# Scores whose two operands span all 128 rows, with a zero-padded copy of K for each head of a pair

## The chip, the cores and the metric

The kernel runs on one core of one Trainium2 chip. The metric is the device time of the whole program in microseconds; lower is better.

## What is computed

One layer of a gated cross-attention block with a routed feed-forward network, on 64 sequences of 128 tokens and 256 features:

```python
x = x + tanh(g_xattn) * attention(layernorm(x), ctx, ctx)      # 16 heads of 16
x = x + tanh(g_ffn) * experts(layernorm(x))

def attention(query, key, value):
    q, k = rope(query @ Wq.T + bq), rope(key @ Wk.T + bk)      # (64, 16, 128, 16)
    v = value @ Wv.T + bv
    out = softmax(q @ k.T * 16 ** -0.5) @ v
    return out @ Wo.T + bo

def experts(h):                                                # 16 experts, 64 tokens each per sequence
    probs = softmax((silu(h @ router_w1) @ router_w2).T)
    weights, index = top_k(probs, 64)
    weights = weights / weights.sum(-1)
    picked = h[index]
    y = (silu(picked @ w1) * (picked @ w2)) @ w3
    return scatter_add(index, y * weights)
```

## The kernel before

Every number is carried as a high and a low part in half precision, so a product is three matmuls (high by high, high by low, low by high; `three_pass`, whose matmuls all carry the line L45). The attention goes tile by tile, a tile being one sequence of 128 tokens; the experts go unit by unit, a unit being one expert with the 64 picked tokens of 8 sequences, that is 512 rows, and each unit has four chunks f = 0..3.

The program has two stages. In the first, tiles 0 to 15 go through attention alone (a loop over t from FIRST = -5 to START = 16). In the second, 128 units run; two units go with one further tile, whose attention steps are written between the chunks of the units by hand, at fixed places s = 0..7. Each engine's order is written out; engines meet by semaphores alone. Input loads, weight loads and the DMA transposes all stand in one queue, SP's, and the scattered additions to the output in POOL's.

The chunk on TensorE is `up_gate` (6 matmuls of 512 columns, shown as bank<-X,W), `up_value` (6 more) and `down` of the unit before (12 of 256 columns, bank<-W,U), then `gather` (bank<-pick,H). Behind them ACT takes the tanh of the gate (`gate_tanh`, into sg), DVE makes the gate (`gate`, in sg) and the product with the value (`gated`, into u32, shown as u), ACT rounds that to its high part (`u_high`) and POOL forms the low part (`u_low`).

Attention scores: `qk_high` (ACT) and `qk_low` (POOL) lay Q and K out in QS and KS, a head having four slots of 16: Q as high, high, low, 0 and K as high, low, high, 0, so that one product over 64 rows holds the three passes. SP turns each by one DMA transpose (`turn_qk`) into QT and KT, where two heads, a pair, share the 128 rows. `scores(n, c)` makes the four matmuls of a quarter of the heads, each from the 64 rows of one head:

```python
part = slice(64 * (c % 2), 64 * (c % 2) + 64)
mm = pe.matmul(dst[...], QT[part, n % 2, pair, :], KT[part, n % 2, pair, :], ...)     # L752
```

`project_out(n)` opens with a matmul that adds the bias from 32 rows (L835), of which bias_row holds something other than zero in two. The other matmuls have 128 rows. In the profile a matmul's rows and columns stand as "64*128", and the loads of the stationary operand are a row of their own, PEld.

Of the kernel before, what the change touches and what calls it, by code (L numbers as in the profile page):

```python
# [6 lines left out]
F16 = mybir.dt.float16  # L7
BF16 = mybir.dt.bfloat16
U32 = mybir.dt.uint32
ALU = mybir.AluOpType  # L10
# [22 lines left out]
def need(engine, semaphore, value):  # L33

    if isinstance(value, int) and value <= 0:
        return
    engine.wait_ge(semaphore, value)  # L37
# [12 lines left out]
def flamingo_kernel(nc, io):  # L50
# [14 lines left out]
    with ctx:  # L65
        def sb(name, shape, dt=F32):
            return ctx.enter_context(nc.sbuf_tensor(name, shape, dt))
# [4 lines left out]
        def sem(name):  # L72
            return ctx.enter_context(nc.semaphore(name))
# [49 lines left out]
        rot_a = sb("rot_a", [P, 2 * D])  # L123
        rot_b = sb("rot_b", [P, 2 * D])
        QS = sb("QS", [P, HEADS, 4, HD], F16)
        KS = sb("KS", [P, HEADS, 4, HD], F16)
        QT = sb("QT", [P, 2, PAIRS, P], F16)
        KT = sb("KT", [P, 2, PAIRS, P], F16)
        V = sb("V", [P, 3, 2, HEADS, HD + 1], F16)
        mn = sb("mn", [P, 2, 4])  # L130
        Pr = sb("Pr", [P, 2, 4, P])
# [37 lines left out]
        split = [nc.dram_tensor(f"w{i + 1}_split", [E, P, 2, D * F // P], F16).ap() for i in range(3)]  # L169
        pick = sb("pick", [P, 2, TILES, QE, 2, TOP], F16)  # L170
        sg = sb("sg", [P, 2, NT])
        u32 = sb("u32", [P, 2, NT])
        U = sb("U", [P, 2, 2, FC, NT], F16)
        Y = sb("Y", [P, TILES, D])
        slots = sb("slots", [P, 2, TILES, 2])
        slot_row = sb("slot_row", [P, 2, TILES], U32)

        banks = [bank(f"bank{b}") for b in range(8)]
        small, M_ps = banks[2], banks[3]
# [18 lines left out]
        def o_cols(n):  # L198
            return vo_bank[:, D:2 * D] if n + 2 < START else M_ps[:, 0:D]
# [38 lines left out]
        s_qk_hi = sem("qk_hi")  # L238
        s_qk_lo = sem("qk_lo")
        s_qT_in = sem("qT_in")  # L240
        s_kT_in = sem("kT_in")
        s_att_hi = sem("att_hi")
        s_att_lo = sem("att_lo")
        s_attT_in = sem("attT_in")
# [112 lines left out]
        def _(sp):  # L357
# [86 lines left out]
            def turn_qk(n):  # L444
                if has(n):
                    sp.wait_ge(s_qk_lo, n + 1)
                    need(sp, s_scores, 4 * (n - 1))
                    need(sp, s_qT_in, 16 * n)
                    need(sp, s_kT_in, 16 * n)
                    sp.dma_start_transpose(QT[:, n % 2, :, :], QS[:, :, :, :].rearrange("p h s d -> p (h s d)")  # L450
                                           ).then_inc(s_qT_in, 16)
                    sp.dma_start_transpose(KT[:, n % 2, :, :], KS[:, :, :, :].rearrange("p h s d -> p (h s d)")
                                           ).then_inc(s_kT_in, 16)

            for t in range(FIRST, START):
                load_ctx(t + 4)
# [41 lines left out]
        @block.gpsimd  # L498
        def _(pool):
            pool.memset(QS[:, :, :, :], 0.0).then_inc(s_zero_set, 1)  # L500
            pool.memset(KS[:, :, :, :], 0.0).then_inc(s_zero_set, 1)
            pool.memset(sixteen[:, :], ATT_UP).then_inc(s_zero_set, 1)
            pool.memset(V[:, :, HI, :, HD:HD + 1], 1.0).then_inc(s_v_ones, 1)
            pool.memset(V[:, :, LO, :, HD:HD + 1], 0.0).then_inc(s_v_ones, 1)
# [109 lines left out]
            def qk_low(n):  # L614
                if has(n):
                    pool.wait_ge(s_qk_hi, n + 1)
                    pool.wait_ge(s_rot, n + 1)
                    pool.tensor_tensor(QS[:, :, 2, :], rot_a[:, 0:D].rearrange("p (h d) -> p h d", d=HD),
                                       QS[:, :, 0, :], ALU.subtract)
                    pool.tensor_tensor(KS[:, :, 1, :], rot_a[:, D:2 * D].rearrange("p (h d) -> p h d", d=HD),  # L620
                                       KS[:, :, 0, :], ALU.subtract).then_inc(s_qk_lo, 1)

            def u_low(u, f):
                pool.wait_ge(s_u_hi, 4 * u + f + 1)
                pool.tensor_tensor(U[:, u % 2, LO, f, :], u32[:, f % 2, :], U[:, u % 2, HI, f, :],  # L625
                                   ALU.subtract).then_inc(s_u_lo, 1)

            def add_rows(u, t):
# [58 lines left out]
        def _(pe):  # L687
# [52 lines left out]
            def scores(n, c):  # L740
                if not has(n):
                    return
                g = 4 * n + c
                if c == 0:
                    pe.wait_ge(s_qT_in, 16 * (n + 1))
                    pe.wait_ge(s_kT_in, 16 * (n + 1))
                need(pe, s_exp_done, g - 1 if n < START else g)
                dst = S_bank(n, c)
                part = slice(64 * (c % 2), 64 * (c % 2) + 64)
                for j in range(4):  # L750
                    pair = 4 * (c // 2) + j
                    mm = pe.matmul(dst[:, P * j:P * (j + 1)], QT[part, n % 2, pair, :],  # L752
                                   KT[part, n % 2, pair, :], start=True, stop=True)
                mm.then_inc(s_scores, 1)

            def turn_p(n, c):
# [67 lines left out]
            def project_out(n):  # L824
                if not has(n):
                    return
                pe.wait_ge(s_attT_in, 16 * (n + 1))
                if n + 2 < START:
                    need(pe, s_x1_done, n)
                    need(pe, s_v_lo, upto(n + 3))  # L830
                else:
                    m_free(n + 2, "o")
                if n == 0:
                    pe.wait_ge(s_bias_set, 1)
                pe.matmul(o_cols(n), sixteen[0:32, :], bias_row[0:32, :], start=True, stop=False,  # L835
                          skip_group_check=True)
                three_pass(pe, o_cols(n), lambda a, k: attT[:, a, k, :],
                           lambda b, k: WT4[:, 3, b, k, :], range(K), first=False).then_inc(s_o_done, 1)
# [196 lines left out]
        def _(act):  # L1035
# [68 lines left out]
            def qk_high(n):  # L1104
                if has(n):
                    act.wait_ge(s_rot, n + 1)
                    need(act, s_qT_in, 16 * n)
                    need(act, s_kT_in, 16 * n)
                    q, k = [rot_a[:, D * i:D * (i + 1)].rearrange("p (h o d) -> p h o d", o=1, d=HD).broadcast_to(
                        [P, HEADS, 2, HD]) for i in range(2)]  # L1110
                    high(QS[:, :, 0:2, :], q)
                    high(KS[:, :, 0:3:2, :], k).then_inc(s_qk_hi, 1)

            def v_high(n):
                if has(n):
# [29 lines left out]
            def u_high(u, f):  # L1145
                act.wait_ge(s_u_done, 4 * u + f + 1)
                need(act, s_y_ps, 4 * (u - 1))
                high(U[:, u % 2, HI, f, :], u32[:, f % 2, :]).then_inc(s_u_hi, 1)

            def rows_of(u):  # L1150
                act.wait_ge(s_sel_sb, u + 1)
# [2 lines left out]
            def gate_tanh(u, f):  # L1154
                n = 4 * u + f
                act.wait_ge(s_g_ps, n + 1)
                need(act, s_u_done, n - 1)
                act.activation(sg[:, f % 2, :], G_ps[:, :], ACT.Tanh, scale=0.5 / W_UP).then_inc(s_th_done, 1)  # L1158

            for t in range(FIRST, START):  # L1160
# [79 lines left out]
        def _(dve):  # L1240
# [227 lines left out]
            def gated(u, f):  # L1468
                n = 4 * u + f
                dve.wait_ge(s_v_ps, n + 1)  # L1470
                dve.wait_ge(s_gate_done, n + 1)
                need(dve, s_u_hi, n - 1)
                need(dve, s_u_lo, n - 1)
                dve.scalar_tensor_tensor(out=u32[:, f % 2, :], in0=V_ps[:, :], scalar=0.5 / (W_UP * W_UP),  # L1474
                                         in1=sg[:, f % 2, :], op0=ALU.mult, op1=ALU.mult).then_inc(s_u_done, 1)

            for t in range(FIRST, START):
# [155 lines left out]
```

## Time and profile before

| | us |
|---|---|
| three runs | 2794.32, 2795.28, 2798.87 (median 2795.28) |
| the profiled execution | 2795.73 |
| its span, first to last instruction | 2793.9 |
| PE busy in the span | 2707.6 (97%) |
| POOL busy | 2038.0 (73%) |
| DVE busy | 1801.1 (64%) |
| ACT busy | 1563.2 (56%) |
| SP's DMA queue, share of the 16 DMA engines' span | 40.4% |

Busy time of PE adds up matmuls by their modelled ends, which overlap the next one's start, so a short pause between two matmuls doesn't show there as idle time. It shows in the starts: in the timeline, the start of a row less the start of the row before is what the row before took of the engine. A window of the profile is counted from the start of the span. The first stage ends, and the first chunk of the units starts, at about 240 us; the last scores are made at about 2230 us.

### The profile page before, as it was taken

To read this page: it belongs to the slowest core of one execution; us is meant where nothing else is said; L and a number is where in the kernel's file an instruction comes from. 1 tells how busy PE (TensorE), PEld (TensorE's weight loads), DVE (VectorE), ACT (ScalarE), POOL (GpSimd) and SP (SyncE) were. 2 spreads that over 40 slices of the span, in tenths; PEclk is the share of its full clock that TensorE was granted. 3 is DMA by queue.
4 is the path that set the end of the run, shared out by engine and by line. 5 is a ranking of instruction groups with operands and counts; after the bars stand their busy time and mean duration, and the time that the engine had idled before them with its cause. 6 is when DMAs were issued, how large, how long until landed. Compare 5 with 4: busy or idle time off the path is not lost. (4 is left out here: it accounts for less than half of the span.)

```text
span 2793.9 us, 62658 instructions
## 1 busy us (share of the span) xinstructions
PE 2707.6 (97%) x21424; PEld 1776.6 (64%) x21424; DVE 1801.1 (64%) x3629; ACT 1563.2 (56%) x3546; POOL 2038.0 (73%) x1994
## 2 busy tenths in 40 slices
PE   5888999999999999999999999999999999999997
PEld 3665666666666666666666666666666666666664
DVE  4797888866676666766666666766667555545543
ACT  4887666655555555555555555555555544444442
POOL 5786787877777777777777777787777766666666
PEclk7899999999999999999999999999999999999999
DMA  4655887765665665665655665665655655555554
GB/s 112 139 126 145 196 221 197 182 152 118 147 133 119 148 132 119 149 131 119 149 129 118 147 133 120 150 130 119 150 125 114 139 133 124 123 130 138 124 123 87
DMA packets 391097, 383.55 MB, mean 137 GB/s; under 512 B 224896, under 2 KB 333440, under 8 KB 390784
## 3 DMA queue, kind: packets, MB, share of 16 engines
q1 hardware_dynamic: 317056, 312.40, 40.4%
q0 software_dynamic: 73728, 67.14, 19.7%
q8 instruction: 176, 2.88, 0.4%
q14 instruction: 137, 1.12, 0.1%
HBM read 228.43 MB, written 100.66 MB: 118 GB/s over the span
## 5 line engine op out<-in xcount | busy, mean ns | idle before, releaser
L45 PE MATMUL bank<-X,W 128*128 128x512 f16 x6144 | 1458.1, 380 | 1.9 <-ACT X L1037 1.5
L636 POOL DMA_INDIRECT out_dram<-Y,slot_row x512 | 805.3, 1573 | 196.6 <-DVE Y L1450 107.8
L625 POOL TENSOR_TENSOR U<-u,U 128x512 f16<-128x512 f32 x512 | 613.4, 1198 | 455.4 <-ACT U L1037 453.4
L45 PEld LDWEIGHTS bank<-X,W 128*128 128x128 f16 x6144 | 575.3, 98 | 565.6 <-DVE u L1474 3.1
L45 PE MATMUL bank<-W,U 128*128 128x256 f16 x6144 | 754.2, 273 | 2.3 <-DVE Y L1450 1.7
L1465 DVE SCALAR_TENSOR_TENSOR sg<-sg,bank 128x512 f32<-128x512 f32 x512 | 351.4, 686 | 512.0 <-ACT sg L1158 511.7
L45 PEld LDWEIGHTS bank<-W,U 128*128 128x128 f16 x6144 | 594.5, 98 | 109.4 <-DVE Y L1450 2.6
L1037 ACT ACTIVATE U<-u 128x512 f16<-128x512 f32 x512 | 323.0, 631 | 582.3 <-DVE u L1474 581.7
L1158 ACT ACTIVATE sg<-bank 128x512 f32<-128x512 f32 x512 | 305.3, 596 | 296.7 <-PE bank L45 295.3
L1037 ACT ACTIVATE X<-bank 128x512 f16<-128x512 f32 (+1 forms) x513 | 302.2, 595 | 263.8 <-PE bank L890 255.7
L1450 DVE TENSOR_SCALAR Y<-bank,slots 128x256 f32<-128x256 f32 x512 | 246.0, 480 | 310.6 <-PE bank L45 308.4
L1474 DVE SCALAR_TENSOR_TENSOR u<-bank,sg 128x512 f32<-128x512 f32 x512 | 349.7, 683 | 15.8 <-DVE sg L1465 0.5
L1073 ACT ACTIVATE Pr<-bank,mn 128x128 f32<-128x128 f32 x1024 | 291.5, 374 | 12.7 <-DVE mn L1284 12.1
L890 PE MATMUL bank<-pick,H 128*128 128x256 f16 x1024 | 195.0, 273 | 6.9 <-DVE pick L1439 5.5
L1284 DVE TENSOR_REDUCE mn<-bank 128x4 f32<-128x512 f32 x256 | 174.4, 681 | 5.6 <-PE bank L752 5.5
L45 PE MATMUL bank<-WT,xT 128*128 128x256 f16 x1152 | 153.5, 281 | 24.3 <-DVE xT L1317 10.9
L1291 DVE TENSOR_TENSOR PT<-bank,PT 128x512 f16<-128x512 f32 x256 | 173.1, 676 | 2.8 <-ACT PT L1037 1.3
L763 PE MATMUL bank<-ident,Pr 128*128 128x128 f32 x1024 | 160.2, 280 | 0.9 <-ACT Pr L1073 0.9
L1037 ACT ACTIVATE PT<-bank 128x512 f16<-128x512 f32 x256 | 153.0, 598 | 2.3 <-PE bank L763 2.0
L45 PEld LDWEIGHTS bank<-V,PT 128*128 128x128 f16 x3072 | 110.9, 96 | 53.8 <-DVE PT L1291 15.8
L45 PEld LDWEIGHTS bank<-WT,xT 128*128 128x128 f16 x1152 | 109.3, 100 | 54.1 <-DVE V L1242 12.0
L1439 DVE TENSOR_TENSOR pick<-POS,iota 128x512 f16<-128x512 f16 x128 | 135.0, 1056 | 0.0
(123 smaller groups left out, 2614.1 us busy)
## 6 DMA issues: line engine op xcount, KB each, us to landing
W<-w_split SPq DMA_DIRECT2D x336, 512.0 KB, 5.5
w_raw<-in_w_dram SPq DMA_DIRECT2D x48, 512.0 KB, 5.1
w_split<-W SPq DMA_DIRECT2D x48, 512.0 KB, 3.2
x_in<-in_x_dram SPq DMA_DIRECT2D x64, 128.0 KB, 2.3
c_in<-in_ctx_dram SPq DMA_DIRECT2D x64, 128.0 KB
x_res<-in_x_dram SPq DMA_DIRECT2D x64, 128.0 KB
out_dram<-x SPq DMA_DIRECT2D x64, 128.0 KB
out_dram<-Y,slot_row POOLq DMA_INDIRECT x512, 5.0
```

Of the source, the lines that this page charges most:

```text
L45: mm = eng.matmul(out, stationary(a, k), moving(b, k), start=(first and n == 0), stop=(last and n == len(todo) - 1), skip_group_check=True)
L625: pool.tensor_tensor(U[:, u % 2, LO, f, :], u32[:, f % 2, :], U[:, u % 2, HI, f, :], ALU.subtract).then_inc(s_u_lo, 1)
L636: pool.indirect_dma_start(out=out_rows, out_offset=bass.IndirectOffsetOnAxis(ap=slot_row[:, u % 2, t:t + 1], axis=0), in_=Y[:, t, :], in_o ...
L890: mm = pe.matmul(dst[:, 256 * k:256 * (k + 1)], H[:, n % RING, half, k * P:(k + 1) * P], pick[:, q % 2, b // 2, :, b % 2, :], start=True, ...
L1037: return act.activation(out, in_, ACT.Copy, scale=scale)
L1073: a = act.activation(Pr[:, c % 2, h, :], S_bank(n, c)[:, h * P:(h + 1) * P], ACT.Exp, bias=mn[:, c % 2, h:h + 1], scale=-1.0)
L1158: act.activation(sg[:, f % 2, :], G_ps[:, :], ACT.Tanh, scale=0.5 / W_UP).then_inc(s_th_done, 1)
L1284: dve.tensor_reduce(mn[:, c % 2, :], S_bank(n, c)[:, :].rearrange("p (h k) -> p h k", h=4), AX_X, ALU.min).then_inc(s_min_done, 1)
L1291: dve.tensor_tensor(PT[:, c % 2, LO, :, :], PT_bank(n, c)[:, :].rearrange("p (h q) -> p h q", h=4), PT[:, c % 2, HI, :, :], ALU.subtract). ...
L1450: dve.tensor_scalar(Y[:, t, :], Y_ps[:, 0:D], slots[:, u % 2, t, 0:1], None, ALU.mult).then_inc(s_y_sb, 1)
L1465: dve.scalar_tensor_tensor(out=sg[:, f % 2, :], in0=sg[:, f % 2, :], scalar=1.0, in1=G_ps[:, :], op0=ALU.add, op1=ALU.mult).then_inc(s_gat ...
L1474: dve.scalar_tensor_tensor(out=u32[:, f % 2, :], in0=V_ps[:, :], scalar=0.5 / (W_UP * W_UP), in1=sg[:, f % 2, :], op0=ALU.mult, op1=ALU.mu ...
```

## The change

KS becomes two copies, one for the even heads of the pairs and one for the odd ones. In each, a pair has 128 columns, of which 64 hold its own head and the other 64 stay at the zero that POOL's memset put there (`K_own` is the view of the written parts, `K_wide` the view that is turned). SP turns the two copies by two DMA transposes into KT, which has one more index for them; each transpose has its semaphore. A score's matmul takes all 128 rows of QT (both heads of the pair) and all 128 rows of KT's copy for the head that is wanted; the other head's rows meet zeros. The bias's matmul reads 128 rows of sixteen and bias_row.

To make room, the buffer u32 goes: `gated` writes its product over the gate in sg. So `gate_tanh(u, f)`, which writes the same half of sg, waits until the high and low parts of the chunk two before are made, where before `gated` waited for them. ACT writes K's high part in two instructions, one for each of its slots, where it was one.

```diff
@@ -123,9 +123,9 @@
         rot_a = sb("rot_a", [P, 2 * D])
         rot_b = sb("rot_b", [P, 2 * D])
         QS = sb("QS", [P, HEADS, 4, HD], F16)
-        KS = sb("KS", [P, HEADS, 4, HD], F16)
+        KS = sb("KS", [P, 2, PAIRS * P + 64], F16)
         QT = sb("QT", [P, 2, PAIRS, P], F16)
-        KT = sb("KT", [P, 2, PAIRS, P], F16)
+        KT = sb("KT", [P, 2, 2, PAIRS, P], F16)
         V = sb("V", [P, 3, 2, HEADS, HD + 1], F16)
         mn = sb("mn", [P, 2, 4])
         Pr = sb("Pr", [P, 2, 4, P])
@@ -169,11 +169,14 @@
         split = [nc.dram_tensor(f"w{i + 1}_split", [E, P, 2, D * F // P], F16).ap() for i in range(3)]
         pick = sb("pick", [P, 2, TILES, QE, 2, TOP], F16)
         sg = sb("sg", [P, 2, NT])
-        u32 = sb("u32", [P, 2, NT])
         U = sb("U", [P, 2, 2, FC, NT], F16)
         Y = sb("Y", [P, TILES, D])
         slots = sb("slots", [P, 2, TILES, 2])
         slot_row = sb("slot_row", [P, 2, TILES], U32)
+
+        K_own = KS[:, :, 0:PAIRS * P].rearrange("p e (a x) -> p e a x", x=P)[:, :, :, 0:64].rearrange(
+            "p e a (s d) -> p e a s d", d=HD)
+        K_wide = KS[:, :, :].rearrange("p e x -> p (e x)")[:, 0:HEADS * P].rearrange("p (e x) -> p e x", e=2)
 
         banks = [bank(f"bank{b}") for b in range(8)]
         small, M_ps = banks[2], banks[3]
@@ -238,7 +241,7 @@
         s_qk_hi = sem("qk_hi")
         s_qk_lo = sem("qk_lo")
         s_qT_in = sem("qT_in")
-        s_kT_in = sem("kT_in")
+        s_kT_in = [sem(f"kT{e}_in") for e in range(2)]
         s_att_hi = sem("att_hi")
         s_att_lo = sem("att_lo")
         s_attT_in = sem("attT_in")
@@ -446,11 +449,12 @@
                     sp.wait_ge(s_qk_lo, n + 1)
                     need(sp, s_scores, 4 * (n - 1))
                     need(sp, s_qT_in, 16 * n)
-                    need(sp, s_kT_in, 16 * n)
+                    for e in range(2):
+                        need(sp, s_kT_in[e], 16 * n)
                     sp.dma_start_transpose(QT[:, n % 2, :, :], QS[:, :, :, :].rearrange("p h s d -> p (h s d)")
                                            ).then_inc(s_qT_in, 16)
-                    sp.dma_start_transpose(KT[:, n % 2, :, :], KS[:, :, :, :].rearrange("p h s d -> p (h s d)")
-                                           ).then_inc(s_kT_in, 16)
+                    for e in range(2):
+                        sp.dma_start_transpose(KT[:, n % 2, e, :, :], K_wide[:, e, :]).then_inc(s_kT_in[e], 16)
 
             for t in range(FIRST, START):
                 load_ctx(t + 4)
@@ -498,7 +502,7 @@
         @block.gpsimd
         def _(pool):
             pool.memset(QS[:, :, :, :], 0.0).then_inc(s_zero_set, 1)
-            pool.memset(KS[:, :, :, :], 0.0).then_inc(s_zero_set, 1)
+            pool.memset(KS[:, :, :], 0.0).then_inc(s_zero_set, 1)
             pool.memset(sixteen[:, :], ATT_UP).then_inc(s_zero_set, 1)
             pool.memset(V[:, :, HI, :, HD:HD + 1], 1.0).then_inc(s_v_ones, 1)
             pool.memset(V[:, :, LO, :, HD:HD + 1], 0.0).then_inc(s_v_ones, 1)
@@ -617,12 +621,13 @@
                     pool.wait_ge(s_rot, n + 1)
                     pool.tensor_tensor(QS[:, :, 2, :], rot_a[:, 0:D].rearrange("p (h d) -> p h d", d=HD),
                                        QS[:, :, 0, :], ALU.subtract)
-                    pool.tensor_tensor(KS[:, :, 1, :], rot_a[:, D:2 * D].rearrange("p (h d) -> p h d", d=HD),
-                                       KS[:, :, 0, :], ALU.subtract).then_inc(s_qk_lo, 1)
+                    pool.tensor_tensor(K_own[:, :, :, 1, :],
+                                       rot_a[:, D:2 * D].rearrange("p (a e d) -> p e a d", e=2, d=HD),
+                                       K_own[:, :, :, 0, :], ALU.subtract).then_inc(s_qk_lo, 1)
 
             def u_low(u, f):
                 pool.wait_ge(s_u_hi, 4 * u + f + 1)
-                pool.tensor_tensor(U[:, u % 2, LO, f, :], u32[:, f % 2, :], U[:, u % 2, HI, f, :],
+                pool.tensor_tensor(U[:, u % 2, LO, f, :], sg[:, f % 2, :], U[:, u % 2, HI, f, :],
                                    ALU.subtract).then_inc(s_u_lo, 1)
 
             def add_rows(u, t):
@@ -743,14 +748,14 @@
                 g = 4 * n + c
                 if c == 0:
                     pe.wait_ge(s_qT_in, 16 * (n + 1))
-                    pe.wait_ge(s_kT_in, 16 * (n + 1))
+                if c < 2:
+                    pe.wait_ge(s_kT_in[c], 16 * (n + 1))
                 need(pe, s_exp_done, g - 1 if n < START else g)
                 dst = S_bank(n, c)
-                part = slice(64 * (c % 2), 64 * (c % 2) + 64)
                 for j in range(4):
                     pair = 4 * (c // 2) + j
-                    mm = pe.matmul(dst[:, P * j:P * (j + 1)], QT[part, n % 2, pair, :],
-                                   KT[part, n % 2, pair, :], start=True, stop=True)
+                    mm = pe.matmul(dst[:, P * j:P * (j + 1)], QT[:, n % 2, pair, :],
+                                   KT[:, n % 2, c % 2, pair, :], start=True, stop=True)
                 mm.then_inc(s_scores, 1)
 
             def turn_p(n, c):
@@ -832,7 +837,7 @@
                     m_free(n + 2, "o")
                 if n == 0:
                     pe.wait_ge(s_bias_set, 1)
-                pe.matmul(o_cols(n), sixteen[0:32, :], bias_row[0:32, :], start=True, stop=False,
+                pe.matmul(o_cols(n), sixteen[:, :], bias_row[:, :], start=True, stop=False,
                           skip_group_check=True)
                 three_pass(pe, o_cols(n), lambda a, k: attT[:, a, k, :],
                            lambda b, k: WT4[:, 3, b, k, :], range(K), first=False).then_inc(s_o_done, 1)
@@ -1105,11 +1110,14 @@
                 if has(n):
                     act.wait_ge(s_rot, n + 1)
                     need(act, s_qT_in, 16 * n)
-                    need(act, s_kT_in, 16 * n)
-                    q, k = [rot_a[:, D * i:D * (i + 1)].rearrange("p (h o d) -> p h o d", o=1, d=HD).broadcast_to(
-                        [P, HEADS, 2, HD]) for i in range(2)]
-                    high(QS[:, :, 0:2, :], q)
-                    high(KS[:, :, 0:3:2, :], k).then_inc(s_qk_hi, 1)
+                    for e in range(2):
+                        need(act, s_kT_in[e], 16 * n)
+                    q = rot_a[:, 0:D].rearrange("p (h o d) -> p h o d", o=1, d=HD)
+                    k = rot_a[:, D:2 * D].rearrange("p (a e d) -> p e a d", e=2, d=HD)
+                    high(QS[:, :, 0:2, :], q.broadcast_to([P, HEADS, 2, HD]))
+                    for slot in (0, 2):
+                        a = high(K_own[:, :, :, slot, :], k)
+                    a.then_inc(s_qk_hi, 1)
 
             def v_high(n):
                 if has(n):
@@ -1145,7 +1153,7 @@
             def u_high(u, f):
                 act.wait_ge(s_u_done, 4 * u + f + 1)
                 need(act, s_y_ps, 4 * (u - 1))
-                high(U[:, u % 2, HI, f, :], u32[:, f % 2, :]).then_inc(s_u_hi, 1)
+                high(U[:, u % 2, HI, f, :], sg[:, f % 2, :]).then_inc(s_u_hi, 1)
 
             def rows_of(u):
                 act.wait_ge(s_sel_sb, u + 1)
@@ -1154,7 +1162,8 @@
             def gate_tanh(u, f):
                 n = 4 * u + f
                 act.wait_ge(s_g_ps, n + 1)
-                need(act, s_u_done, n - 1)
+                need(act, s_u_hi, n - 1)
+                need(act, s_u_lo, n - 1)
                 act.activation(sg[:, f % 2, :], G_ps[:, :], ACT.Tanh, scale=0.5 / W_UP).then_inc(s_th_done, 1)
 
             for t in range(FIRST, START):
@@ -1469,9 +1478,7 @@
                 n = 4 * u + f
                 dve.wait_ge(s_v_ps, n + 1)
                 dve.wait_ge(s_gate_done, n + 1)
-                need(dve, s_u_hi, n - 1)
-                need(dve, s_u_lo, n - 1)
-                dve.scalar_tensor_tensor(out=u32[:, f % 2, :], in0=V_ps[:, :], scalar=0.5 / (W_UP * W_UP),
+                dve.scalar_tensor_tensor(out=sg[:, f % 2, :], in0=V_ps[:, :], scalar=0.5 / (W_UP * W_UP),
                                          in1=sg[:, f % 2, :], op0=ALU.mult, op1=ALU.mult).then_inc(s_u_done, 1)
 
             for t in range(FIRST, START):
```

On SP's queue, one iteration of the second stage (units from 16 on); QT, KT, attT and hT are what the transposes write, W<-w_split are the expert weights. Before:

```order
L442 DMA x_in<-in_x_dram 128x256 [waits x_in_done,xn_ready]
L450 DMA_TRANSPOSE QT<-QS 128x8x128 [waits qT_in,kT_in,scores,qk_lo]
L452 DMA_TRANSPOSE KT<-KS 128x8x128
L390 DMA W<-w_split 128x2048 [waits y_ps]
L390 DMA W<-w_split 128x2048 [waits g_ps]
```

With the change:

```order
L445 DMA x_in<-in_x_dram 128x256 [waits x_in_done,xn_ready]
L454 DMA_TRANSPOSE QT<-QS 128x8x128 [waits kT0_in,qT_in,kT1_in,scores,qk_lo]
L457 DMA_TRANSPOSE KT<-KS 128x8x128 x2
L393 DMA W<-w_split 128x2048 [waits y_ps]
L393 DMA W<-w_split 128x2048 [waits g_ps]
```

There is one transpose more of the same size in front of the weights, and nothing else moves on the queue.

On ACT, at the place s = 5 of the second stage, from one tanh of the gate to the next. Before:

```order
L1158 ACTIVATE sg<-bank 128x512 [waits u_done,g_ps]
L1037 ACTIVATE PT<-bank 128x512 [waits pv,p_T]
L1101 ACTIVATE xn<-x_in,ln_shift,ln_rs 128x256 [waits xT_ps,x_in_done,ln1_shift]
L1037 ACTIVATE QS<-rot_a 128x16x32 [waits kT_in,qT_in,rot]
L1037 ACTIVATE KS<-rot_a 128x32x16
L1037 ACTIVATE U<-u 128x512 [waits y_ps,u_done]
```

With the change:

```order
L1167 ACTIVATE sg<-bank 128x512 [waits u_lo,u_hi,g_ps]
L1042 ACTIVATE PT<-bank 128x512 [waits pv,p_T]
L1106 ACTIVATE xn<-x_in,ln_shift,ln_rs 128x256 [waits xT_ps,x_in_done,ln1_shift]
L1042 ACTIVATE QS<-rot_a 128x16x32 [waits kT0_in,kT1_in,qT_in,rot]
L1042 ACTIVATE KS<-rot_a 128x2x8x16 x2
L1042 ACTIVATE U<-sg 128x512 [waits y_ps,u_done]
```

K's instruction of 512 elements a partition has become two of 256, and the tanh waits for POOL's low part (u_lo). TensorE's order is the same before and after.

## Rows read from the trace of the kernel before

**Rows 1.** Stretches: us, PE, PEld, DVE, ACT, POOL busy, PEclk, DMA share, GB/s.
```profile
45.00:240.50 195.50, 161.75 (x1870) 123.11 (x1868) 155.27 (x364) 159.40 (x463) 140.47 (x219) 0.89 0.57 119
240.50:2240.00 1999.50, 1990.34 (x15911) 1306.36 (x15910) 1350.65 (x2693) 1163.27 (x2644) 1510.22 (x1451) 1.00 0.63 143
```
**Rows 2.** Waits of PE from 240.5 us to the end: total, times, longest.
```profile
PE bank L890 <- DVE pick L1439: 3.9, 5, 1.2
PE bank L45 <- ACT r_z L1065: 3.5, 12, 0.4
```
**Rows 3.** Timeline of PE: start us, us, instruction (rows x columns).
```profile
1508.83 0.45 PE L45 MATMUL bank<-V,PT 128*128 128x17 f16 x12
1509.22 0.28 PE L835 MATMUL bank<-bias_row,sixteen 32*128 32x256 f16 x1
1509.43 0.83 PE L45 MATMUL bank<-WT,attT 128*128 128x256 f16 x6
...
1512.06 1.46 PE L45 MATMUL bank<-X,W 128*128 128x512 f16 x6
1513.45 0.39 PE L752 MATMUL bank<-KT,QT 64*128 64x128 f16 x4
1513.78 1.47 PE L45 MATMUL bank<-X,W 128*128 128x512 f16 x6
1515.08 1.47 PE L45 MATMUL bank<-WT,xT 128*128 128x256 f16 x12
1516.39 1.47 PE L45 MATMUL bank<-W,U 128*128 128x256 f16 x12
...
1525.98 0.50 PE L45 MATMUL bank<-hT,rw 128*128 128x128 f16 x6
1526.31 1.47 PE L45 MATMUL bank<-W,U 128*128 128x256 f16 x12
...
1530.43 0.45 PE L45 MATMUL bank<-V,PT 128*128 128x17 f16 x12
1530.74 0.82 PE L45 MATMUL bank<-WT,xT 128*128 128x256 f16 x6
```
**Rows 4.** Timeline of the weight loads around the scores of rows 3.
```profile
1513.45 0.22 PEld L752 LDWEIGHTS bank<-KT,QT 64*128 64x128 f16 x4 [0.42 <-issue]
...
1514.87 0.42 PEld L45 LDWEIGHTS bank<-WT,xT 128*128 128x128 f16 x3
```
**Rows 5.** Groups of PE's instructions from 240.5 us on: count | busy, mean ns.
```profile
L752 PE MATMUL bank<-KT,QT 64*128 64x128 f16 x764 | 75.3, 219 | 0.0
...
L835 PE MATMUL bank<-bias_row,sixteen 32*128 32x256 f16 x50 | 13.9, 278 | 0.5 <-ACT t_e L1125 0.5
```
**Rows 6.** A group of weight loads, whole span: count | busy, mean ns.
```profile
L45 PEld LDWEIGHTS bank<-hT,rw 128*128 128x128 f16 x384 | 26.1, 98 | 21.1 <-DMA hT<-H 7.4 <-issue 1.1
```
**Rows 7.** Timeline of ACT in the first stage.
```profile
144.12 0.62 ACT L1037 ACTIVATE KS<-rot_a 128x512 f16<-128x512 f32 x1
144.64 1.13 ACT L1073 ACTIVATE Pr<-bank,mn 128x128 f32<-128x128 f32 x4
145.64 0.41 ACT L1037 ACTIVATE V<-bank 128x256 f16<-128x256 f32 x1
145.90 0.63 ACT L1037 ACTIVATE PT<-bank 128x512 f16<-128x512 f32 x1
```
**Rows 8.** Timeline of SP's queue: start us, us of issuing.
```profile
80.71 1.33 SPq L452 DMA_TRANSPOSE KT<-KS  x1
```
**Rows 9.** Timeline of PE in the first stage.
```profile
92.91 0.82 PE L45 MATMUL bank<-hT,rw 128*128 128x128 f16 x6 [7.34 <-DMA hT<-H]
...
146.56 0.83 PE L45 MATMUL bank<-WT,xT 128*128 128x256 f16 x6 [0.76 <-DVE V L1242]
```
**Rows 10.** Timeline of POOL, the latest low part of a chunk.
```profile
503.21 2.14 POOL L625 TENSOR_TENSOR U<-u,U 128x512 f16<-128x512 f32 x1
```
**Rows 11.** Timeline of ACT, the tanh two chunks after the one in rows 10.
```profile
506.90 0.60 ACT L1158 ACTIVATE sg<-bank 128x512 f32<-128x512 f32 x1 [0.70 <-PE bank L45]
```

## The prediction

> **What bounds the kernel now.** I read the stretches first. From 240.5 to 2240 us, where attention and experts run together, PE is busy 1990 of 1999.5 us at a granted clock of 1.00 (the 2.4 GHz level), while POOL has 1510, DVE 1351 and ACT 1163 [rows 1]. The list of PE's waits confirms it: from 240.5 us to the end the largest are 3.9 us for the picks and 3.5 us for ACT's r_z [rows 2]. So in the second stage the time is the length of PE's own stream, and a change there is worth what it adds to or takes from that stream. In the first stage no engine stands out: PE 162, ACT 159, DVE 155 and POOL 140 of 195.5 us [rows 1].
>
> Busy time can't show a pause inside the stream, since a matmul's row reaches over the start of the next; starts can. In the timeline six matmuls of 512 columns take 1515.08 - 1513.78 = 1.30 us to the next start when the experts or a projection follow, but 1513.45 - 1512.06 = 1.39 us when scores follow [rows 3]: 0.09 us are lost on the way into the scores. The four scores then take 1513.78 - 1513.45 = 0.33 us. Six matmuls of the same 128 columns on 128 rows (hT) take 1526.31 - 1525.98 = 0.33 us, 0.055 each, so four would take 0.22; the other 0.11 us is lost inside and on the way out. The bias's matmul shows the same: twelve matmuls of 17 columns take 0.31 us before a projection (1530.43 to 1530.74) but 0.39 before the bias (1508.83 to 1509.22), and the bias itself takes 0.21 (to 1509.43), where 256 columns on 128 rows take 1.31 / 12 = 0.11 (1515.08 to 1516.39) [rows 3]. The weight loads say why. The load for the 1515.08 matmul starts at 1514.87, under the matmul before it; the first load of the scores starts at 1513.45, with their first matmul, after 0.42 us in which the load side waited for nothing that shows [rows 4]. It isn't fetched ahead where the count of rows changes. Nothing else is alike in scores and bias: one has 128 columns and a wait, the other 256 columns, and elsewhere such matmuls run without a pause.
>
> **The change part by part.**
>
> *Scores and bias on 128 rows.* Each group of four scores should lose 0.09 + 0.11 = 0.20 us, each bias 0.08 + 0.10 = 0.18 us. From 240.5 us on there are 764 / 4 = 191 groups and 50 biases [rows 5]: 191 x 0.20 + 50 x 0.18 = 38.2 + 9.0 = 47.2 us off a stream that nothing else holds up. Bounds: nothing, if the pause hangs on something other than rows; 47.2 if it goes wholly.
>
> *What eats part of it.* Where PE waits for another engine, starting earlier only lengthens the wait. The seventeen waits for picks and r_z [rows 2] could each take back one group's 0.20 us, so 0 to 3.4 us. I take the middle, 1.7.
>
> *The first stage.* Its 65 groups and 14 biases carry 65 x 0.20 + 14 x 0.18 = 15.5 us of the same pauses, but PE waits there in every tile, as for DVE's V at 146.56 (0.76 us) [rows 9], so most of this becomes a longer wait. Between 0 and 15.5 us I take 2, near the low end, because ACT and DVE are almost as full as PE [rows 1].
>
> *ACT's K in two instructions.* One of 512 elements holds ACT for 144.64 - 144.12 = 0.52 us; one of 256, V's high part, for 145.90 - 145.64 = 0.26 [rows 7]. Two give 0.52, or up to some 0.64 if each pays a larger fixed cost. So 0 to 0.12 us a tile. In the second stage ACT's idle 836 us [rows 1] covers it. In the first stage it stands in front of the exps and V, which the next tile's chain needs; 14 tiles x 0.12 = 1.7 us, and I take that end. POOL's low part of K keeps its 256 elements; its strides change, which no row prices; POOL's idle 489 us [rows 1] covers it in the second stage, and in the first it adds to the way to the transposes, priced with them.
>
> *A third transpose.* It holds SP's queue for 1.33 us [rows 8] in every tile, ahead of the weights, c_in and hT. In the second stage PE waits for no weight and no transpose at all [rows 2], so 0, with a DMA share of 0.63 [rows 1] as cover. In the first stage hT stands closer: once PE waits 7.34 us for it [rows 9], behind transposes and the experts' weights, and that wait grows by the 1.3 us. In the other tiles the queue pauses for POOL before each turn of Q and K and can catch up: 0 up to 14 x 1.33 = 18.6 us if it can't, and I take 1.3 in all, since no other wait for hT shows among PE's long ones. The copy for the odd heads is only needed a quarter of a tile after the even one, which its own semaphore allows.
>
> *No u32.* `gate_tanh` now waits for POOL's low part of two chunks earlier; behind it on ACT are the chunk's exps and high parts, and the gate on DVE waits for it. The closest case that I found: POOL ends at 503.21 + 2.14 = 505.35 and the tanh starts at 506.90 [rows 10, 11], 1.55 us later. It would cost from the point where POOL is 1.6 us later; nothing makes POOL later, so 0.
>
> *POOL's longer memset* lies in the first microseconds under the input loads: 0.
>
> Sum: -47.2 + 1.7 - 2.0 + 1.7 + 1.3 = -44.5 us. Against the profiled execution's 2795.73 that is 2751.2; the median of the runs is 0.45 us lower, so I say 2750.8.
>
> **The rivals.** (a) *The first stage gains too*: its pauses lie on the chain through V and the exps. For it: PE is its fullest engine. Against: its waits in each tile. With 10 to 15 us more, 2736 to 2741.
>
> (b) *SP's queue falls behind in the first stage*: hT late by 1.33 us in 14 tiles, 18.6 us less the 1.3 counted: 2768. Against: the queue waits for POOL once a tile.
>
> (c) *Only one side of the pause goes*, for instance if the matmul after the scores still pays: 191 x 0.09 + 50 x 0.08 = 21.2 us in place of 47.2, so 2777. Against: on both sides the neighbour has 128 rows, and the change makes all three alike.
>
> (d) *The pause stays*, because it hangs on the scores' operands rather than their rows: 2795.3 + 1.7 + 1.3 = 2798. Against: the bias, with other operands, shows it.
>
> (e) *The other side, slower*: loads for 128 rows can't run under a matmul that uses the same rows, so each score would stand 0.098 us for its load [rows 6] and then 0.055: four take 0.61 in place of 0.33 + 0.09, 0.19 more, 191 x 0.19 = 36 us, 2831. It decides if the load of a score starts only after the score before. Against: hT's six loads of 98 ns on 128 rows fit six matmuls in 0.33 us [rows 3, 6], which they couldn't one after the other. The Trainium skill has such a rule, in "TensorE: Matmul & The Clock Gate", section "Part 3: Packing small matmuls — row/col tiling": loads overlap with matmuls in flight only when the row group differs. It speaks against this change, and by it the time would be that 2831. By that rule hT's matmuls couldn't stand as they do, so the trace disagrees with it here and I go by the rows.
>
> **How the numbers follow.** My forecast, the pause gone and the first stage about level, gets 0.78, with a range of its own of 2742 to 2760: from a first stage that gives back 8 us more than I counted to one that loses 8 more. (a) 0.07, (b) 0.05, (c) 0.04, (d) 0.03, (e) 0.03. From 2739 to 2764 lies the forecast with a part of (a) and nothing of the rest; it holds a little over 8 in 10. A measurement of this kernel tells a change from none at about 0.2%, 5.6 us. Faster by more: the forecast, (a), (b) and (c), 0.94; within: (d), 0.03; slower: (e), 0.03.
>
> **What would show it.** Right: in the timeline the six matmuls of 512 columns before scores take 1.30 us, the four scores 0.22, the bias 0.11, and the first load of the scores starts under the matmul before. The second stage, 240.5 to 2240, comes out some 45 us shorter; PE's waits there stay under 15 us in all; KT's transposes number 128 and no wait names them; no tanh waits for POOL's U. Wrong: scores that still take 0.33 us (d), or 0.6 (e); a longer first stage with PE waiting for hT in most tiles (b); tanh rows that name POOL.

## The result and the profile after

The changed kernel takes 2755.11 us in the median of five runs (2751.86 to 2758.16), the kernel before 2795.28 in five (2792.96 to 2798.87). The ratio is 0.9859, with a 95% interval of 0.9848 to 0.987: 39 us less (36 to 42). The forecast was 2750.8 us, within 2739 to 2764. The profiled execution took 2751.86 us with a span of 2750.1, against 2795.73 and 2793.9.

The stretches of [rows 1] after the change; columns are us, busy time of PE, PEld, DVE, ACT and POOL, PEclk, DMA share and GB/s:

```profile
45.00:240.50 195.50, 147.75 (x1865) 124.43 (x1864) 154.07 (x362) 160.47 (x479) 139.91 (x217) 0.92 0.69 142
240.50:2240.00 1999.50, 1986.81 (x16224) 1344.97 (x16223) 1383.60 (x2743) 1177.47 (x2728) 1537.56 (x1479) 1.00 0.68 153
```

In the second stage PE is still full, at the same clock, but in the same 1999.5 us it now gets through 16224 matmuls where it was 15911. In the first stage PE is less busy than before (148 us for 162), at a granted clock of 0.92 for 0.89, and the DMA engines more (0.69 for 0.57).

The timeline of PE where the places of [rows 3] now stand (start, us, instruction):

```profile
1482.64 0.45 PE L45 MATMUL bank<-V,PT 128*128 128x17 f16 x12
1482.95 0.27 PE L840 MATMUL bank<-bias_row,sixteen 128*128 128x256 f16 x1
1483.06 0.82 PE L45 MATMUL bank<-WT,attT 128*128 128x256 f16 x6
...
1485.67 1.46 PE L45 MATMUL bank<-X,W 128*128 128x512 f16 x6
1486.97 0.39 PE L757 MATMUL bank<-KT,QT 128*128 128x128 f16 x4
1487.19 1.46 PE L45 MATMUL bank<-X,W 128*128 128x512 f16 x6
1488.48 1.47 PE L45 MATMUL bank<-WT,xT 128*128 128x256 f16 x12
```

Read the differences of the starts. The six matmuls ahead of the scores take 1486.97 - 1485.67 = 1.30 us, close to the six behind them (1488.48 - 1487.19 = 1.29); the four scores take 0.22; the twelve ahead of the bias 0.31; the bias 0.11. Each is the figure that was forecast. The busy column alone would have hidden it: the scores' row reads 0.39 us before and after. For comparison below, the gather's two matmuls of 256 columns take 1485.67 - 1485.45 = 0.22 us in the changed kernel:

```profile
1485.45 0.38 PE L895 MATMUL bank<-pick,H 128*128 128x256 f16 x2
```

The weight loads at the same place, answering to [rows 4]:

```profile
1485.57 1.07 PEld L45 LDWEIGHTS bank<-X,W 128*128 128x128 f16 x6
1486.75 0.43 PEld L757 LDWEIGHTS bank<-KT,QT 128*128 128x128 f16 x4
1487.14 1.02 PEld L45 LDWEIGHTS bank<-X,W 128*128 128x128 f16 x6
```

The first load of the scores starts at 1486.75, 0.22 us ahead of its matmul and under the one before; the load side no longer stands still.

PE's waits in the first stage (45 to 240.5 us; total, times, longest), after the change and then before it:

```profile
PE bank L45 <- DVE PT L1300: 14.9, 22, 1.8
PE bank L45 <- DVE V L1251: 13.1, 12, 2.1
PE bank L45 <- DMA hT<-H: 11.1, 4, 6.8
```
```profile
PE bank L45 <- DVE PT L1291: 10.1, 16, 2.2
PE bank L45 <- DVE V L1242: 9.9, 12, 1.6
PE bank L45 <- DMA hT<-H: 7.3, 1, 7.3
```

PE waits longer for its three largest suppliers here, and for hT four times, where before it waited once.

### The profile page after: what moved, and what is told of

The parts are those of the page before. It is cut to its first block and busy times, and to the rows that moved or that the text cites. A ratio compares the mean times of both kernels' runs of the same rounds, so it can differ in the third digit from the quotient of the medians.

```text
span 2750.1 us, 62403 instructions
## 1 busy us (share of the span) xinstructions
PE 2647.4 (96%) x21424; PEld 1788.7 (65%) x21424; DVE 1809.1 (66%) x3629; ACT 1559.4 (57%) x3610; POOL 2036.8 (74%) x1994
## 5 line engine op out<-in xcount | busy, mean ns | idle before, releaser
L630 POOL TENSOR_TENSOR U<-sg,U 128x512 f16<-128x512 f32 x512 | 615.4, 1202 | 440.9 <-ACT U L1042 440.2
L45 PEld LDWEIGHTS bank<-X,W 128*128 128x128 f16 x6144 | 582.3, 98 | 548.1 <-DVE sg L1481 4.7
L1042 ACT ACTIVATE U<-sg 128x512 f16<-128x512 f32 x512 | 323.1, 631 | 599.8 <-DVE sg L1481 599.3
L1481 DVE SCALAR_TENSOR_TENSOR sg<-bank,sg 128x512 f32<-128x512 f32 x512 | 350.0, 684 | 17.4
```

What stands on the lines that cost most here:

```text
L45: mm = eng.matmul(out, stationary(a, k), moving(b, k), start=(first and n == 0), stop=(last and n == len(todo) - 1), skip_group_check=True)
L630: pool.tensor_tensor(U[:, u % 2, LO, f, :], sg[:, f % 2, :], U[:, u % 2, HI, f, :], ALU.subtract).then_inc(s_u_lo, 1)
L1042: return act.activation(out, in_, ACT.Copy, scale=scale)
L1481: dve.scalar_tensor_tensor(out=sg[:, f % 2, :], in0=V_ps[:, :], scalar=0.5 / (W_UP * W_UP), in1=sg[:, f % 2, :], op0=ALU.mult, op1=ALU.mul ...
```

## The experiments

All are compared with the kernel before on the same chip. Each has five to eleven runs, experiments 4 and 10 have four.

**1. The bias alone.** The kernel before with

```diff
-                pe.matmul(o_cols(n), sixteen[0:32, :], bias_row[0:32, :], start=True, stop=False,
+                pe.matmul(o_cols(n), sixteen[:, :], bias_row[:, :], start=True, stop=False,
```

Expected: 

> The kernel before with one edit: the bias's matmul reads 128 rows. If the pause hangs on a change of the number of rows between neighbouring matmuls (theory), each of the 50 biases after 240 us loses 0.18 us: 9.0 us, up to 11.5 with the first stage, so 2784 to 2786 us against 2795; the row of the bias takes 0.11 us in the timeline. If it hangs on the scores' operands or on K's new layout (rival), nothing: 2795.

Measured: 2783.19 us against 2793.4, ratio 0.9958 (0.9944 to 0.9971), 12 us less (8 to 16), where 9 to 11.5 were expected. The bias in this run's timeline:

```profile
1501.82 0.45 PE L45 MATMUL bank<-V,PT 128*128 128x17 f16 x12
1502.12 0.27 PE L835 MATMUL bank<-bias_row,sixteen 128*128 128x256 f16 x1
1502.23 0.82 PE L45 MATMUL bank<-WT,attT 128*128 128x256 f16 x6
...
1504.85 1.46 PE L45 MATMUL bank<-X,W 128*128 128x512 f16 x6
1506.24 0.39 PE L752 MATMUL bank<-KT,QT 64*128 64x128 f16 x4
1506.56 1.47 PE L45 MATMUL bank<-X,W 128*128 128x512 f16 x6
```

The bias takes 0.11 us and the twelve ahead of it 0.30, while the scores, left on 64 rows, keep their 1.39 and 0.32. Here, between matmuls on 128 rows, a matmul that adds 96 rows of zeros takes less than one that leaves them out (0.11 us against 0.21 [rows 3]).

**2. The buffer alone.** The kernel before with the product in sg and the moved wait:

```diff
-                dve.scalar_tensor_tensor(out=u32[:, f % 2, :], in0=V_ps[:, :], scalar=0.5 / (W_UP * W_UP),
+                dve.scalar_tensor_tensor(out=sg[:, f % 2, :], in0=V_ps[:, :], scalar=0.5 / (W_UP * W_UP),
...
-                need(act, s_u_done, n - 1)
+                need(act, s_u_hi, n - 1)
+                need(act, s_u_lo, n - 1)
```

Expected: 

> The kernel before with one edit: the product is written over the gate in sg, and the tanh waits for the low part. Theory: no cost and no gain, 2795 within 3 us, and no tanh that waits for POOL. Rival (the place of the buffers or the moved wait matters): a part of the 40 us shows here, or a loss of more than 5.

Measured: 2793.57 against 2793.4 us, ratio 0.9999 (0.999 to 1.0008): nothing. But the tanh does wait, in ACT's list of waits over the whole span:

```profile
ACT sg L1158 <- POOL U L624: 4.7, 6, 1.2
```

Six tanhs of 512 wait, up to 1.2 us. The time shows that such a wait was covered; that it would not occur was wrong.

**3. The rows back.** The changed kernel with only the matmuls' rows as before:

```diff
+                part = slice(64 * (c % 2), 64 * (c % 2) + 64)
...
-                    mm = pe.matmul(dst[:, P * j:P * (j + 1)], QT[:, n % 2, pair, :],
-                                   KT[:, n % 2, c % 2, pair, :], start=True, stop=True)
+                    mm = pe.matmul(dst[:, P * j:P * (j + 1)], QT[part, n % 2, pair, :],
+                                   KT[part, n % 2, c % 2, pair, :], start=True, stop=True)
...
-                pe.matmul(o_cols(n), sixteen[:, :], bias_row[:, :], start=True, stop=False,
+                pe.matmul(o_cols(n), sixteen[0:32, :], bias_row[0:32, :], start=True, stop=False,
```

Expected: 

> The changed kernel with only the matmuls' rows as before: scores on the 64 rows of one head, bias on 32 rows; K's two copies, both transposes, ACT's two instructions and sg stay. Theory: the pauses come back whole, 47 us in the second stage, and what the other parts cost stands beside them: 2795 plus 0 to 5, so 2795 to 2800. Rival (the gain is in the layout, the semaphores or the buffers): it stays near 2755.

Measured: 2804.83 against 2793.4 us, ratio 1.0036 (1.0022 to 1.005). The whole gain is gone, and what remains, the data movement, costs 10 us (6 to 14), where 0 to 5 were expected. The first chunk of the units tells in which stage. Its row in this run, and in the changed kernel:

```profile
246.66 3.68 PE L45 MATMUL bank<-X,W 128*128 128x512 f16 x9 [1.49 <-ACT X L1043]
```
```profile
236.98 3.36 PE L45 MATMUL bank<-X,W 128*128 128x512 f16 x8 [1.49 <-ACT X L1042]
```

Before it is at 237.69. So with the data movement alone the first stage is 9.0 us longer, and with the rows it is 9.7 shorter again. These are single executions, and the first stage differs by a microsecond or two between them (238.42 in another one of the changed kernel). In the second stage, from the start of the first chunk to that of the last, the kernel before takes 2769.59 - 237.69 = 2531.9 us, this run 2778.95 - 246.66 = 2532.3 and the changed kernel 2725.88 - 236.98 = 2488.9: the data movement costs 0.4 there and the rows bring 43.4.

**4. A pause where there was none.** The changed kernel with the gather's two matmuls on half the rows, so that it leaves half the tokens out of what is picked; the instructions and their order stay:

```diff
-                    mm = pe.matmul(dst[:, 256 * k:256 * (k + 1)], H[:, n % RING, half, k * P:(k + 1) * P],
-                                   pick[:, q % 2, b // 2, :, b % 2, :], start=True, stop=True)
+                    mm = pe.matmul(dst[:, 256 * k:256 * (k + 1)], H[0:64, n % RING, half, k * P:(k + 1) * P],
+                                   pick[0:64, q % 2, b // 2, :, b % 2, :], start=True, stop=True)
```

Expected: 

> The changed kernel with other matmuls made short: the gather's two matmuls (256 columns) use rows 0 to 63 of 128, so half the tokens are left out of what is picked. Theory: each of the 496 gathers after 240 us gets a pause on both sides as the bias had, 0.18 to 0.19 us: 89 to 94 us more, 2844 to 2849 against 2755, and 64 rows by themselves cost nothing (the second matmul still 0.11 us after the first). Rival (the scores and the bias are special): no change, 2755; matmuls of half the rows might even be quicker.

Measured: 2849.46 us, 94.4 more than the changed kernel; ratio to the kernel before 1.0198 (1.0182 to 1.0213). From first to last chunk it takes 2823.64 - 240.11 = 2583.5 us, 94.6 more than the changed kernel, 0.191 for each of 496 gathers. In the timeline:

```profile
1512.72 1.46 PE L45 MATMUL bank<-X,W 128*128 128x512 f16 x6
1514.11 0.39 PE L895 MATMUL bank<-pick,H 64*128 64x256 f16 x2
1514.43 1.48 PE L45 MATMUL bank<-W,U 128*128 128x256 f16 x12
```

The six matmuls ahead take 1.39 us, the scores' old figure, and the gather 0.32 where it took 0.22 with 128 rows. Other operands, another width and another place give the same pause, so the pause is nothing special to the scores.

**5. The third transpose alone.** The sg kernel of experiment 2 with K turned a second time into a buffer that nothing reads; the next turn on SP's queue and ACT's next K wait for it too:

```diff
+                    sp.dma_start_transpose(KT2[:, :, :], KS[:, :, :, :].rearrange("p h s d -> p (h s d)")
+                                           ).then_inc(s_kT2_in, 16)
```

Expected: 

> The kernel before, with the product in sg to make room, and K turned a second time into a buffer that nothing reads; the next turn and ACT's K wait for it. The rows-back run costs 9 us more than before, all in the first stage. Theory (the queue: the third transpose delays what stands behind it, hT above all): 6 to 9 us over before, first chunk at 244 to 247 us against 237.7. Rival (ACT's two instructions, or POOL's strides): under 2 us.

Measured: 2801.32 against 2793.36 us, ratio 1.0025 (1.0016 to 1.0034): 7 us. The profiled execution is the quickest of the eleven, and its first chunk, at 240.46 where 244 to 247 was expected, shows only 2.8 us of it; where the rest lies can't be read from it. PE's waits in the first stage show one place, hT, late four times as in the changed kernel:

```profile
PE bank L45 <- DMA hT<-H: 12.5, 4, 7.8
```

**6. ACT's two instructions alone.** The kernel before with

```diff
-                    high(KS[:, :, 0:3:2, :], k).then_inc(s_qk_hi, 1)
+                    for slot in (0, 2):
+                        a = high(KS[:, :, slot, :], rot_a[:, D:2 * D].rearrange("p (h d) -> p h d", d=HD))
+                    a.then_inc(s_qk_hi, 1)
```

Expected: 

> The kernel before, with K's high part written by two instructions on ACT, one for each slot. Theory (the queue makes the first stage longer): 0 to 2 us. Rival (ACT is what the first stage lacks): 5 us or more, first chunk at 243 us or later.

Measured: 2796.32 against 2793.36 us, ratio 1.0011 (1.0002 to 1.002): 3 us (0.6 to 5.6), the first chunk at 239.72. That lies between the two expectations (0 to 2, and 5 or more), and the interval reaches into both. With experiment 5 this makes 10 us, the cost that experiment 3 found for both together, so the account has no need for POOL's strides or the longer memset, though intervals this wide leave room for some microseconds of either.

**7. The second copy later in the queue.** The changed kernel; in the first stage the odd heads' transpose stands behind hT:

```diff
                 turn_h(t - 3)
+                if t > FIRST:
+                    turn_k1(t + 1)
                 load_res(t - 1)
...
-                turn_qk(t + 2)
+                turn_qk(t + 2, (0,) if t + 1 < START else (0, 1))
```

Expected: 

> The changed kernel with one move in the first stage: the second of K's two transposes goes behind c_in and hT of the next tile in the queue, where it still lands ahead of the scores that read it. Theory (the queue): 4 to 8 us less than the changed kernel, 2747 to 2751, with PE's waits for hT back near 7 us. Rival (ACT or POOL): 2755 within 2.

Measured: 2772.15 us, ratio 0.9912 (0.9899 to 0.9926): by the ratios 15 us slower than the changed kernel, where 4 to 8 faster was expected; the first chunk is at 257.16. PE's wait for hT is back to one of 6.1 us, as expected, but its wait for V has grown to 33.5. PE's list in the first stage, ACT's, and one of ACT's waits in its timeline:

```profile
PE bank L45 <- DVE V L1257: 33.5, 16, 4.8
PE bank L45 <- DMA hT<-H: 6.1, 1, 6.1
```
```profile
ACT QS L1048 <- DMA KT<-KS: 23.4, 8, 8.4
```
```profile
145.43 0.63 ACT L1048 ACTIVATE QS<-rot_a 128x512 f16<-128x512 f32 x1 [3.83 <-DMA KT<-KS]
145.97 0.70 ACT L1048 ACTIVATE KS<-rot_a 128x256 f16<-128x256 f32 x2
146.58 1.12 ACT L1084 ACTIVATE Pr<-bank,mn 128x128 f32<-128x128 f32 x4
```

ACT must not write the next tile's K into KS until the last transpose of this one has landed, and the exps stand behind it on ACT. That the odd copy is read late on PE doesn't help while its source is wanted early. In the changed kernel the same wait exists: 1.4 us in the first stage from 45 us on, and 6.0 with one of 4.6 us before that. The kernel before has none.

```profile
ACT QS L1042 <- DMA KT<-KS: 6.0, 5, 4.6
```

**8 and 9. Two KS.** To free ACT from that wait, the odd tiles of the first stage get a second KS in the half of X that is idle until the units run; experiment 9 adds the late transpose of experiment 7; 10 is the changed kernel again.

```diff
+        KS_two = flat16[:, 8192:8192 + KS_size].rearrange("p (e x) -> p e x", e=2)
...
-                        need(act, s_kT_in[e], 16 * n)
+                        need(act, s_kT_in[e], 16 * (n - 1 if n <= START else n))
```

Expected of 8: 

> The changed kernel with a second KS for the odd tiles of the first stage (in the half of X that is free until the units run), so that ACT writes the next K without waiting until the third transpose of the last one has landed. ACT's waits for KT come to 1.4 us in the changed kernel, and 23.4 us in the run with the late second copy. Theory (both the wait for the landing and hT's place in the queue cost, the second more): 1 to 3 us less than the changed kernel, first chunk at 234 to 236 us against 237.0. Rival (the landing hardly matters): the same within 1 us.

Expected of 9: 

> The same with the second copy's transpose behind c_in and hT of the next tile. Theory: what made the late copy slow was ACT's wait for its landing before the next K; with two KS that wait is gone, hT is 1.3 us earlier, and the run is 4 to 9 us under the changed kernel, first chunk at 228 to 233 us, PE's waits for hT near 7 us. Rival (the transposes themselves load the DMA engines, wherever they stand): no better than the run with two KS alone.

Expected of 10: 

> The changed kernel again, beside the other two on the same chip: 2755 within 3 us, ratio to the kernel before 0.985 to 0.987.

Measured, against 2794.71: 2752.72 us (ratio 0.9848, 0.9835 to 0.9861), 2753.55 (0.9845, 0.9831 to 0.9858) and 2754.95 (0.9857, 0.9842 to 0.9872). The two are 2.2 and 1.4 us under the changed kernel, which the intervals don't separate; the first chunks are at 237.18 and 237.05, where 234 to 236 and 228 to 233 were expected. ACT no longer waits for KT in either. In run 9 PE's waits in the first stage are

```profile
PE bank L45 <- DVE PT L1313: 18.4, 21, 2.6
PE bank L45 <- DVE V L1264: 14.0, 14, 1.7
PE bank L45 <- DMA hT<-H: 5.7, 1, 5.7
```

The wait for hT is back to one, as hoped, and PE's waits for DVE are longer instead. The theory of 9, 4 to 9 us, misses. That of 8, 1 to 3 us, has its time but not its first chunk, and isn't shown. By these medians neither ACT's wait nor hT's place is worth more than about 2 us once the rows are changed.

## Why the prediction was right, step by step

*The bound.* Right: in the second stage 43.4 of the 47.2 us that left PE's stream left the time.

*The pause hangs on the number of rows.* Shown from both sides: taking the change of rows away removes it (experiment 1, and 3 against the changed kernel), making one elsewhere creates it (experiment 4). A rival that was not named, that short matmuls are slow in themselves, falls too. In a narrow window of the timeline, before and then after, the fourth score of a group stands by itself:

```profile
1513.63 0.22 PE L752 MATMUL bank<-KT,QT 64*128 64x128 f16 x1
1513.78 0.39 PE L45 MATMUL bank<-X,W 128*128 128x512 f16 x1
```
```profile
1487.13 0.22 PE L757 MATMUL bank<-KT,QT 128*128 128x128 f16 x1
1487.19 0.38 PE L45 MATMUL bank<-X,W 128*128 128x512 f16 x1
```

From the first score to the fourth it is 1513.63 - 1513.45 = 0.18 us, 0.06 from one to the next, about the same as on 128 rows (1487.13 - 1486.97 = 0.16). The fourth then takes 0.15 us to the next matmul on 128 rows, where it takes 0.06 with the change. So the time is lost at the two changes, 0.09 us each way, and next to nothing of it inside the group. That the missing early load is what the pause consists of was read from the load rows of both kernels, not tested apart. Rival (d), that the pause stays, and rival (c), that one side of it goes, fell in the timeline.

*Scores and bias, 47.2 us, less 1.7 for waits.* 43.4 were measured in the second stage, so 3.8 us were eaten in place of 1.7. PE's listed waits from 240.5 us to the end add up to 11.2 us before and 15.0 after, a rise of 3.8 as well. The largest new one is for DVE's product in sg:

```profile
PE bank L45 <- DVE sg L1481: 2.0, 5, 0.8
```

Nearly half of it sits in the first tiles of the stage: of the 319.5 us from 240.5 on, PE is busy 314.3 before and 312.5 after, so the time not busy rises by 1.8 us.

*The first stage, 2 us gained and 3.0 lost.* Both terms were too small, and that their errors nearly cancel is luck: the first chunk is at 236.98 us for 237.69, where the forecast had +1.0. Experiment 3 against the changed kernel puts the gain at 9.7 us by the first chunk, so rival (a) was partly true. The third transpose, sized at 1.3 us, measured 7. ACT's two instructions, sized at 1.7, measured 3, with 1.7 inside the interval; on ACT itself they take 143.00 - 142.39 = 0.61 us a tile in place of 0.52, 1.3 us in 14 tiles.

```profile
142.39 0.71 ACT L1042 ACTIVATE KS<-rot_a 128x256 f16<-128x256 f32 x2
143.00 1.12 ACT L1078 ACTIVATE Pr<-bank,mn 128x128 f32<-128x128 f32 x4
```

The step that failed for the transpose was that the queue could catch up in the other tiles: hT is late in four tiles, and ACT waits for KT, a wait that I had not listed because I looked at who reads the copy and not at who writes its source next. So rival (b) was partly true as well. In the ratios, 39 us of gain is some 49 from the rows less 10 for the data movement; I had 47.5 less 3.

These waits don't make up the whole cost, and one thing was overlooked, the granted clock. From 45 us to the first chunk, before, in experiment 3 and in the changed kernel:

```profile
45.00:237.69 192.69, 158.95 (x1861) 122.02 (x1858) 155.21 (x363) 158.71 (x461) 140.47 (x219) 0.90 0.57 120
45.00:246.66 201.66, 168.41 (x1860) 128.40 (x1858) 155.78 (x363) 160.96 (x477) 141.12 (x219) 0.85 0.67 137
45.00:236.98 191.98, 144.24 (x1856) 123.16 (x1855) 153.73 (x361) 159.50 (x477) 139.91 (x217) 0.93 0.70 144
```
```profile
PE bank L45 <- DMA hT<-H: 6.6, 3, 3.5
```

In experiment 3, whose wait for hT is the second fence, PE waits no longer for hT than before (6.6 us for 7.3), but it is busy 9.5 us longer for as many matmuls, at a granted clock of 0.85 for 0.90. In the changed kernel the clock is 0.93. So a part of the 9.0 us lost and of the 9.7 regained may go with the clock, and no run here takes the two apart. The mean clock alone doesn't set the time either: experiment 2 has 0.88 from 45 us on and its first chunk at 237.51. How the late transposes cost what they cost therefore stays open in part.

*No u32 at nothing.* The time was right, the reason was not: the tanh waits for POOL in six chunks of experiment 2 and the wait is covered. In the changed kernel it waits in three, 2.1 us in all. So two of the signs that the prediction gave did not hold: a tanh does wait for POOL's U, and a wait does name KT (ACT's, experiment 7).

```profile
ACT sg L1167 <- POOL U L630: 2.1, 3, 0.7
```

*Rival (e) and the rule behind it.* The Trainium skill, "TensorE: Matmul & The Clock Gate", section "Part 3: Packing small matmuls — row/col tiling", says that loads overlap with matmuls in flight only when the row group differs; the same section also names a background weight buffer that a load may go to ahead of time. The trace disagrees with the first: loads on all 128 rows start under 128-row matmuls (1486.75 above). Where a load of these rows starts late, the number of rows changes.

## What to carry to other kernels

Where TensorE is the bound, read the starts of neighbouring matmuls, not their durations, and look for the places where the number of rows changes: here each visit to a shorter shape and back cost 0.18 to 0.20 us, nearly as much as the four 128-column matmuls of a visit take (0.22). Padding with zeros to the neighbours' rows cost nothing on TensorE here; the price is the padded data's movement, so count the queue that carries it and the engine that wants the source buffer back. Between matmuls of one short shape no pause shows (0.06 us from score to score on 64 rows as on 128), so what counts is how often the shape changes; no run here shows a short matmul to be quicker than a full one.

## What was not expected of the hardware

That leaving rows out costs and adding zeros doesn't: 0.11 us for the bias on 128 rows against 0.21 on 32, and 0.22 us for two gather matmuls on 128 rows against 0.32 on 64, with 0.09 more on the matmuls ahead. The queue's part surprised as well: a transpose that nothing reads, 1.3 us of issuing in each tile, cost 7 us (4.5 to 9.5), in a stage where PE is not full. Part of it shows as hT coming late; the rest isn't accounted for.
